# Two layers of cross attention and experts on eight cores: the own rows' router choice moved into another bank and other beats

## The chip, the cores and the metric

The kernel runs on the 8 cores of one Trainium2 chip, with the same program on each and no exchange between them. The metric is device time in microseconds (us), that of the slowest core. The tensor engine is TensorE (PE in the rows, PEld for its weight loads), VectorE is DVE, ScalarE is ACT, GpSimd is POOL, SyncE is SP; SP here only issues transfers.

## The reference

A batch of 4 sequences of 512 rows of width 128 goes through two layers. Each layer is a cross attention to a context of 154 rows and a layer of experts, both with a residual and a layer norm without weights ahead. The first experts' layer picks one of 8 experts a row, and an expert takes only the first 256 rows that chose it (over all 2048 rows in order):

```python
x = x + _L0_xattn_ref(_layernorm(x), ctx_768, ctx_768, ...)   # 16 heads of 8
x = x + _L0_ffn_ref(_layernorm(x), wg, W, b)                  # top 1 of 8, capacity 256
x = x + _L1_xattn_ref(_layernorm(x), ctx_768, ...)            # 8 heads of 64
x = x + _L1_ffn_ref(_layernorm(x), gate_w, ...)               # 4 of 16 in 2 of 4 groups, and a shared expert

logits = xt @ wg;  probs = softmax(logits);  idx = argmax(probs)
mask = one_hot(idx, E);  locations = cumsum(mask, axis=0) - mask
mask = mask * (locations < C)
gate = sum(probs * mask)
out = gate * (xt @ W[idx].T + b[idx])                         # for the rows kept
```

## The kernel before

Each core owns 256 rows (two tiles of 128). A row's place within its expert depends on the choices of all rows before it, so each core computes the first attention and the choice for all 2048 rows, and everything after that for its own 256 rows alone.

**Beats.** The first attention is 8 jobs (batch b = k // 2, half of the heads), 10 score tiles each. It is written as a loop over beats; on each engine beat t holds the instructions that the tables at the top of the file put there, in the order of the loop's body. Beats 0 to 79 each have one score product on TensorE (bank 4 or 5, two tiles in flight), and one exponential on ScalarE. Job k's maxima (TensorE products into banks 2 and 3, or 6 and 7, reduced by VectorE) stand at beats 10k-18 to 10k-9, the turning of the maxima on TensorE at 10k-7 and their negated copy on ScalarE at 10k-6 (`MAX_TURN`, `MAX_OUT`). The weighted sums of job k (`unit`, bank 1) stand at 10k+6, 10k+9 and 10k+11; ScalarE copies the result at 10k+11, TensorE turns it at 10k+13, VectorE normalises it at 10k+14. For every second job the attended rows are turned at 10k+15, copied at 10k+16 (ScalarE), and the router's logits of a batch follow at 10k+17, their copy, turning and the choice (VectorE, `first_choice`) at 10k+18 to 10k+20. Bank 0 (`MISC`) is shared by all these small products.

Within a beat TensorE takes: score, maximum, values of a batch, turning of maxima, weighted sum, turning of values, turning of attended, logits, turning of logits, then the steps of the own rows, the spreadings, the bias, the expert products, places, keys. VectorE takes: normalisation, choice of a batch, maxima, keys' copies, centring, then the own rows' steps. ScalarE takes the copies of values ahead of the exponential and all other copies behind it.

**Own rows.** Their router choice is a chain of steps: turning of the normalised rows (`OWN_TURN`, TensorE), copy (`OWN_COPY`, ScalarE), logits (`OWN_LOGIT`, TensorE), maximum and shift (`OWN_SHIFT`, VectorE), exponential (`OWN_EXP`, ScalarE), choice (`OWN_CHOICE`, VectorE, some 14 small instructions), turning of the mask (`OWN_HOT`, TensorE) and its two copies (`OWN_HOT_OUT`, ScalarE). Before, these stand at beats 63 to 71 and use banks 2 and 3, which the maxima have left by then. Then come 8 spreadings of the mask (`spread`, TensorE, banks 2 and 3), each followed by VectorE's product of the spread mask with the rows, 8 expert products into banks 6 and 7 that a bias product opens, and, for the second layer, the keys (`keys1`) and their folding with the query weights (`fold1`). `PLACES` counts the rows chosen before; `LAST_PLACES` adds the last batch and waits for its choice. After it the folds begin, and the rest of the program is the same list in both kernels.

Values of batch 3 go through bank 0 (`VALUES_AT`, `VALUES_IN`), between the negated maxima of job 6 and the turning of those of job 7.

**Line numbers in the rows.** L763 is a score, L749 a maximum, L776 a weighted sum, L797 the turning of maxima, L804 of values, L814 of the attended rows, L680 values of a batch, L823 and L826 the two parts of a batch's logits (rows and attended), L850 the own turning, L928 the own logits, L946 the bias, L950 the expert products, L711 the keys, L724 the folds. On ScalarE L502 is the exponential, L537 the copy of the weighted sum, L550 the copy of the own rows. On VectorE L1195 is the reduction of a maximum, L1206 the reciprocal of a normalisation, L1274 and L1275 the own shift.

Of the kernel before, what the change touches and what calls it, by code (L numbers as in the profile page):

```python
# [11 lines left out]
ACT = mybir.ActivationFunctionType  # L12
# [8 lines left out]
B = 4  # L21
# [50 lines left out]

VALUES_AT = {(0, 0): -17, (0, 1): -16, (1, 0): -12, (1, 1): -11, (2, 0): -6, (2, 1): -4, (3, 0): 57, (3, 1): 58}
VALUES_IN = {0: -15, 1: -10, 2: -3, 3: 60}
STATS_AT = {2: 3}
# [13 lines left out]
OWN_OUT, OWN_LN, OWN_SCALE, OWN_TURN, OWN_COPY, OWN_LOGIT, OWN_SHIFT, OWN_EXP, OWN_CHOICE, OWN_HOT, OWN_HOT_OUT = \  # L89
    37, 40, 42, 63, 64, 65, 66, 67, 68, 70, 71  # L90
EXPERT_IN, EXPERT_BIAS, EXPERT_MM = 73, 79, (79, 80, 81, 82, 85, 87, 89, 89)
KEYS1, PLACES, LAST_PLACES, CENTRE1 = 84, 85, 91, 83

# [65 lines left out]
def build(nc, x, xT, ctxT, w_kv, w_first, w_kv1, w_late, be, cf, cb, kones, out):  # L159
# [3 lines left out]
    with es:  # L163
        def sb(name, shape, dt=F32):
# [116 lines left out]
        s = {n: es.enter_context(nc.semaphore(n)) for n in (  # L281
            "ld_c0 ld_ctx ld_x0 ld_x1 ld_x2 ld_x3 ld_xr ld_wkv wk3 wq3 minus qd_sub qd_low2 q1_sub ld_wf0 ld_wf ld_wl ld_tail ld_cf0 ld_cf "
            "kd_ps kd_hi kd_lo kd_st qd_ps qd_hi qd_lo "
# [20 lines left out]
        def _(sp):  # L304
# [41 lines left out]
            for k in range(JOBS):  # L346

                b, h = k // 2, k % 2
                sp.wait_ge(s["a_neg"], k + 1)
                if k == 0:  # L350
                    sp.wait_ge(s["qst_zero"], 1)
                if k == 2:
                    sp.wait_ge(s["qst_zero_late"], 1)
                sp.dma_start(qst[KR:KM, b, 2 * h:2 * h + 2, :].rearrange("a g (t n) -> a (g t) n", t=QT), negm[:, k % 2, :])\
                    .then_inc(s["a_ng_st"], 16)

                if k < B - 1:
                    load_queries(k + 1)
                if k == 1:
                    sp.dma_start(xr[:], xT).then_inc(s["ld_xr"], 16)  # L360
                if 0 <= (part := k - 2) < WL_PARTS:
                    c = slice(part * wl_n // WL_PARTS, (part + 1) * wl_n // WL_PARTS)
                    sp.dma_start(wl[:, c], w_late[:, c]).then_inc(s["ld_wl"], 16)
                if k == WL_PARTS + 2:
                    sp.dma_start(wkv1[:], w_kv1).then_inc(s["ld_tail"], 16)
                    sp.dma_start(cbs[:], cb.bitcast(BF16)).then_inc(s["ld_tail"], 16)
                    sp.dma_start(bes[:], be).then_inc(s["ld_tail"], 16)
            sp.wait_ge(s["r3"], OT)
# [58 lines left out]
        def _(act):  # L427
# [76 lines left out]
            for beat in range(FIRST_BEAT, LAST_BEAT + 1):  # L504
# [38 lines left out]
                if (k := job_at(beat, LOGIT_OUT)) is not None and k % 2:  # L543
                    act.wait_ge(s["a_lg"], k // 2 + 1)
                    if k // 2:
                        act.wait_ge(s["a_lgT"], k // 2)
                    a.activation(lgs[:], ps[MISC][:, 0:P], ACT.Copy).then_inc(s["a_lgs"], 1)
                if beat == OWN_COPY:
                    act.wait_ge(s["ln_xT1"], 1)
                    a.activation(lnT[:, 0, :], ps[2][:, 0:OWN], ACT.Copy).then_inc(s["ln_T1"], 1)  # L550
                if beat == OWN_EXP:
# [75 lines left out]
        def _(pe):  # L627
# [38 lines left out]
            def values_in(b, half):  # L666

                if half == 0:
                    if b == 0:
                        pe.wait_ge(s["ctx_pad"], 1)  # L670
                        pe.wait_ge(s["qd_lo"], 2)
                    if b == 1:
                        pe.wait_ge(s["qd_low2"], 1)
                    if b == 2:
                        pe.wait_ge(s["v0_in"], 2)
                    if b == 3:
                        pe.wait_ge(s["a_neg"], 7)
                n = NG0 * VS
# [25 lines left out]
            def keys1():  # L704

                pe.wait_ge(s["ld_tail"], 48)
                pe.wait_ge(s["a_exp"], JT * JOBS)
                for n, bank in enumerate(K1_BANKS):
                    for r in range(2):
                        p = 2 * n + r  # L710
                        last = mm(ps[bank][:, r * NK:(r + 1) * NK], wk1[:, p * P:(p + 1) * P], ctx[0:DC, 0, :],  # L711
                                  start=True, stop=True)
                    last.then_inc(s["k1_ps"], 1)

            def fold1(p):
# [3 lines left out]
                pe.wait_ge(s["wq_centred"], 1)  # L719
                if FOLD1_BANKS[p] == 2:  # L720
                    pe.wait_ge(s["b_mx"], E0)
                if FOLD1_BANKS[p] == VALUES:
# [59 lines left out]
            def maxima_turn(k):  # L782
# [33 lines left out]

            def logits(b):
                pe.wait_ge(s["a_ate"], b + 1)
                if b == 0:
                    pe.wait_ge(s["xr_bias"], 1)  # L820

                for q in range(QT):
                    mm(ps[MISC][32 * q:32 * q + 32, 0:P], wgc[:], xr[:, (QT * b + q) * P:(QT * b + q + 1) * P],  # L823
                       start=True, stop=False)
                for q in range(QT):
                    last = mm(ps[MISC][32 * q:32 * q + 32, 0:P], wogc[:], aoT0[:, q * P:(q + 1) * P],  # L826
                              start=False, stop=True)
# [29 lines left out]
            for beat in range(FIRST_BEAT, LAST_BEAT + 1):  # L857
# [64 lines left out]
                if beat == OWN_TURN:  # L922
                    pe.wait_ge(s["a_mx"], MG * JOBS)
                    own_turn(1, 2)
                if beat == OWN_LOGIT:
                    pe.wait_ge(s["ln_T1"], 1)
                    for q in range(OT):
                        last = mm(ps[3][:, q * E0:(q + 1) * E0], lnT[:, 0, q * P:(q + 1) * P], wg, start=True, stop=True)  # L928
                    last.then_inc(s["b_lg"], 1)
                if beat == OWN_HOT:  # L930
                    pe.wait_ge(s["ld_tail"], 48)
                    pe.wait_ge(s["b_mk"], 1)
# [177 lines left out]
        def _(dve):  # L1110
# [130 lines left out]
            for beat in range(FIRST_BEAT, LAST_BEAT + 1):  # L1241
# [299 lines left out]
```

## Time and profile before

| | |
|---|---|
| median of 3 runs | 162.25 us (162.09 to 162.77) |
| profiled execution | 163.14 us |
| its span on the slowest core (core 6) | 161.3 us |
| spans of the cores | 157.0 to 161.3 us |
| TensorE busy | 146.9 us (91%) |
| VectorE busy | 106.6 us (66%) |
| ScalarE busy | 86.2 us (53%) |
| chain that ended last | TensorE 70%, VectorE 13%, transfers 7%, ScalarE 4% |

The span runs from a core's first instruction to its last; the profiled execution's time also holds what lies around it. Times in the rows count from the start of the span. Beat 52 starts at 89.65 us, beat 62 at 99.90, beat 79 at 114.90; the last places are done at 126.12.

### The profile page before, as it was taken

The page shows a single profiled execution, that of the slowest core. Times are in us where ns is not written, and L with a number is a line of the kernel's source. Part 1 is how long each engine was busy: PE and PEld are TensorE (multiplying, and loading weights), DVE is VectorE, ACT ScalarE, POOL GpSimd, SP SyncE. Part 2 cuts the span into 40 slices and gives each one's busy share as a digit, 9 for nine tenths or more (in the row PEclk, how much of TensorE's full clock was granted, in tenths as well). Part 3 has the DMA queues.
Part 4 walks back from the last instruction along what each step waited for, and adds up shares of the span by engine and source line. Part 5 has one row for each costly group of instructions (what it writes and reads, how often), then busy time and mean ns, then how long its engine had stood idle before and what let it go on. Part 6 is the DMA issues. An engine that isn't in the chain of part 4 may idle for free.

```text
span 161.3 us, 2742 instructions; the slowest of 8 cores (157.0 to 161.3 us)
## 1 busy us (share of the span) xinstructions
PE 146.9 (91%) x955; PEld 83.0 (51%) x955; DVE 106.6 (66%) x300; ACT 86.2 (53%) x189; POOL 32.1 (20%) x39
## 2 busy tenths in 40 slices
PE   7399989996998988999979999899999999999992
PEld 2144379471434334343424462433379689987782
DVE  5994773578588568597876963264447677354882
ACT  3051930238466667676656747878512449514930
POOL 8724996001800057000100000000000120001000
PEclk9969975599999999999999999999999999999999
DMA  4852130024032937404022062000000000000001
GB/s 91 218 174 67 44 66 0 4 57 140 2 83 41 333 105 251 156 0 153 0 67 90 0 181 94 4 4 0 0 0 4 0 0 0 4 0 0 2 4 33
DMA packets 7549, 9.96 MB, mean 62 GB/s; under 512 B 2056, under 2 KB 6144, under 8 KB 7408
## 3 DMA queue, kind: packets, MB, share of 16 engines
q1 hardware_dynamic: 6976, 9.33, 19.3%
q10 hardware_dynamic: 560, 0.46, 1.1%
q8 instruction: 8, 0.13, 0.3%
q14 instruction: 5, 0.04, 0.1%
HBM read 8.06 MB, written 1.67 MB: 60 GB/s over the span
## 4 chain that ended last, share of the span: by engine, by line
PE 70%; DVE 13%; DMA 7%; ACT 4%; issue 3%; SPq 1%; DVEq 0%; ACTq 0%
PE banks L776 12%; PE banks L749 9%; PE banks L763 8%; PE banks L633 4%; PE banks L680 4%; DMA asked<-negm 4%; DVE mx L1195 3%; PE banks L1076 3%; PE banks L1011 3%; PE banks L985 3%; PE banks L1105 2%; PE banks L950 2%; DMA asked<-q_parts 2%; DVE v L1158 2%; PE banks L689 2%
## 5 line engine op out<-in xcount | busy, mean ns | idle before, releaser
L1195 DVE TENSOR_REDUCE mx<-banks 128x4 f32<-128x616 f32 x64 | 49.0, 804 | 20.3 <-PE banks L749 20.0
L502 ACT ACTIVATE pt<-banks 128x512 f32<-128x512 f32 x80 | 45.3, 594 | 19.1 <-PE banks L763 18.9
L763 PE MATMUL banks<-asked,keys 128*128 128x512 f16 x80 | 29.9, 383 | 1.0 <-ACT pt L502 0.4
L749 PE MATMUL banks<-keys,asked 128*128 128x308 f16 x128 | 28.7, 315 | 2.3 <-DMA asked<-q_parts 1.2
L776 PE MATMUL banks<-pt,v 128*32 128x512 f32 x192 | 25.6, 605 | 0.0
L749 PEld LDWEIGHTS banks<-keys,asked 128*128 128x128 f16 x128 | 12.5, 107 | 14.1 <-DVE mx L1195 4.0
L763 PEld LDWEIGHTS banks<-asked,keys 128*128 128x128 f16 x80 | 8.0, 102 | 20.8 <-ACT pt L502 14.7
L417 POOL TENSOR_TENSOR rstd<-ve,consts_f 128x2 f32<-128x2 f32 x3 | 2.2, 719 | 73.4 <-DVE ve L1141 57.2
L633 PE MATMUL banks<-zeros 128*128 128x512 bf16 x36 | 11.8, 479 | 1.2 <-DVE zeros L1156 1.2
L680 PEld LDWEIGHTS banks<-wkv,ctx_wide 112*128 112x128 f32 x64 | 9.7, 229 | 0.4
L393 POOL TENSOR_SCALAR xn<-xs,mv,rstd 128x128 f32<-128x128 f32 x12 | 9.4, 793 | 0.3
L680 PE MATMUL banks<-wkv,ctx_wide 112*128 112x36 f32 x64 | 9.3, 301 | 0.0
L537 ACT ACTIVATE oT<-banks 128x512 f32<-128x512 f32 x8 | 4.8, 597 | 8.1 <-PE banks L776 8.1
L414 POOL TENSOR_SCALAR xr<-xr,w_first_s 128x2048 f32<-128x2048 f32 x1 | 5.4, 5444 | 14.2 <-DMA xr<-xT 14.2
L385 POOL TENSOR_TENSOR rstd<-ve,consts_f 128x4 f32<-128x4 f32 x4 | 4.1, 1023 | 19.5 <-DVE ve L1141 19.5
L633 PEld LDWEIGHTS banks<-zeros 128*128 128x128 bf16 x36 | 4.2, 119 | 7.1 <-issue 4.1
L776 PEld LDWEIGHTS banks<-pt,v 128*32 128x32 f32 x192 | 3.8, 108 | 6.2 <-issue 3.8
L1295 DVE TENSOR_TENSOR mxr<-banks,lnT 128x256 f32<-128x256 f32 x8 | 3.3, 422 | 5.5 <-PE banks L833 5.2
L465 ACT ACTIVATE lnT<-banks 128x512 f32<-128x512 f32 x4 | 2.4, 597 | 5.5 <-PE banks L663 5.5
L479 ACT ACTIVATE v<-banks 128x144 f32<-128x144 f32 x8 | 1.9, 302 | 6.3 <-PE banks L680 6.3
L804 PE MATMUL banks<-consts_f,oT 128*128 128x128 f32 x32 | 4.9, 276 | 0.2 <-ACT oT L537 0.2
L950 PE MATMUL banks<-w_late_s,mxr 128*128 128x128 f32 x32 | 4.9, 288 | 0.0
(208 smaller groups left out, 225.1 us busy)
## 6 DMA issues: line engine op xcount, KB each, us to landing
w_late_s<-w_late SPq DMA_DIRECT2D x4, 596.0 KB, 4.2
q_parts<-qp SPq DMA_DIRECT2D x9, 128.0 KB, 2.4
asked<-q_parts SPq DMA_DIRECT2D x6, 192.0 KB, 3.3
xs<-x SPq DMA_DIRECT2D x4, 256.0 KB, 7.5
xr<-xT SPq DMA_DIRECT2D x1, 1024.0 KB, 8.0
consts_b<-const_b SPq DMA_DIRECT2D x1, 608.0 KB
wkv<-w_kv SPq DMA_DIRECT2D x1, 451.5 KB
k_parts<-kp SPq DMA_DIRECT2D x3, 115.5 KB
```

Source lines behind the costliest of these rows:

```text
L393: g.tensor_scalar(xn[:, b, i, :], xs[:, t, :], mv[:, t, 0:1], rstd[:, t:t + 1], ALU.subtract, ALU.mult).then_inc(s["ln_xnp"], 1)
L414: g.tensor_scalar(xr[:], xr[:], bo0c, None, ALU.add).then_inc(s["xr_bias"], 1)
L502: a.activation(pt0[:, t % PT, :], ps[SCORES[t % 2]], ACT.Exp, scale=SCALE0).then_inc(s["a_exp"], 1)
L633: mm(ps[bank], zeros[:, 0:P], zeros[:], start=True, stop=True)
L680: last = mm(ps[VALUES_BANK[b]][:, w * n:(w + 1) * n], ctx_wide[:, b, WINDOW_AT[w]:WINDOW_AT[w] + P], wv0[:, WINDOWS[w][1]], start=True, st ...
L749: last = mm(ps[MAXIMA[t % 2] + r][:, 0:2 * NK], qst[:, b, g, i * P:(i + 1) * P], kst[:, key_at(b, g), r * 2 * NK:(r + 1) * 2 * NK], start= ...
L763: mm(ps[SCORES[t % 2]], kst[:, key_at(b, g), j * P:(j + 1) * P], qst[:, b, g, :], start=True, stop=True).then_inc(s["a_s"], 1)
L776: last = mm(ps[VALUES][c:c + VW, :], v0[:, k // 2, 2 * (k % 2) + g, 2 * ENTRY[j, z]:2 * ENTRY[j, z] + 2] .rearrange("p a w -> p (a w)"), p ...
L804: last = transpose(ps[VALUES][:, q * P:(q + 1) * P], oT[:, k % 2, q * P:(q + 1) * P], ident)
L950: last = mm(ps[6 + q][:, 0:D], mxr[:, e, q * P:(q + 1) * P], weT[:, e, :], start=False, stop=(e == E0 - 1))
L985: last = mm(ps[MAXIMA[n % 2] + r][:, 0:2 * NK], rows1[:, i * P:(i + 1) * P], folded[:, 2 * g + r], start=True, stop=True)
L1195: v.reduce_max(mx[:, k % 2, :, m % 2, m // 2].rearrange("p (r a) -> p r a", r=2), banks[:, at:at + 2, 0:2 * NK].rearrange("p r (a k) -> p ...
```

## The change

The own rows' turning, copy, logits, shift and exponential move from beats 63 to 67 to beats 51, 52, 56, 57 and 58, and into bank 0. The choice moves from beat 68 to 64, the mask's turning and copies from 70 and 71 to 67 and 68, the spreadings from 73 to 80 to 69 to 76. The values of batch 3 move one beat later, from 57 and 58 to 58 and 59 (copy 60 to 61). The bias moves from beat 79 to 77, the expert products from (79, 80, 81, 82, 85, 87, 89, 89) to (78, 80, 82, 84, 84, 88, 90, 90), the keys from 84 to 77 and into banks 2 and 3, the centring from 83 to 78, the places from 85 to 86. The last batch's logits go to bank 4 and are split: the part of the rows stands with the places, the attended part stays in beat 87. The constants `cbs` are loaded one job earlier and have a semaphore of their own.

```diff
-VALUES_AT = {..., (3, 0): 57, (3, 1): 58}
-VALUES_IN = {0: -15, 1: -10, 2: -3, 3: 60}
+VALUES_AT = {..., (3, 0): 58, (3, 1): 59}
+VALUES_IN = {0: -15, 1: -10, 2: -3, 3: 61}
...
 OWN_OUT, OWN_LN, OWN_SCALE, OWN_TURN, OWN_COPY, OWN_LOGIT, OWN_SHIFT, OWN_EXP, OWN_CHOICE, OWN_HOT, OWN_HOT_OUT = \
-    37, 40, 42, 63, 64, 65, 66, 67, 68, 70, 71
-EXPERT_IN, EXPERT_BIAS, EXPERT_MM = 73, 79, (79, 80, 81, 82, 85, 87, 89, 89)
-KEYS1, PLACES, LAST_PLACES, CENTRE1 = 84, 85, 91, 83
+    37, 40, 42, 51, 52, 56, 57, 58, 64, 67, 68
+EXPERT_IN, EXPERT_BIAS, EXPERT_MM = 69, 77, (78, 80, 82, 84, 84, 88, 90, 90)
+KEYS1, PLACES, LAST_PLACES, CENTRE1 = 77, 86, 91, 78
...
-K1_BANKS, FOLD1_BANKS, V1_BANKS = (4, 5), (2, 4, 5, 1), (1, 0, 1)
+K1_BANKS, FOLD1_BANKS, V1_BANKS = (2, 3), (2, 5, 4, 1), (1, 0, 1)
+LAST_LOGITS = 4
...
+                if k == WL_PARTS + 1:
+                    sp.dma_start(cbs[:], cb.bitcast(BF16)).then_inc(s["ld_cb"], 16)
                 if k == WL_PARTS + 2:
+                    sp.dma_start(bes[:], be).then_inc(s["ld_tail"], 16)
                     sp.dma_start(wkv1[:], w_kv1).then_inc(s["ld_tail"], 16)
-                    sp.dma_start(cbs[:], cb.bitcast(BF16)).then_inc(s["ld_tail"], 16)
-                    sp.dma_start(bes[:], be).then_inc(s["ld_tail"], 16)
...
                 if beat == OWN_COPY:
                     act.wait_ge(s["ln_xT1"], 1)
-                    a.activation(lnT[:, 0, :], ps[2][:, 0:OWN], ACT.Copy).then_inc(s["ln_T1"], 1)
+                    a.activation(lnT[:, 0, :], ps[MISC][:, 0:OWN], ACT.Copy).then_inc(s["ln_T1"], 1)
...
             def values_in(b, half):
                     if b == 3:
-                        pe.wait_ge(s["a_neg"], 7)
+                        pe.wait_ge(s["b_sh"], 1)
...
             def keys1():
-                pe.wait_ge(s["ld_tail"], 48)
-                pe.wait_ge(s["a_exp"], JT * JOBS)
+                pe.wait_ge(s["ld_tail"], 32)
+                pe.wait_ge(s["b_mx"], E0)
...
             def maxima_turn(k):
+                if k == 6:
+                    pe.wait_ge(s["ln_T1"], 1)
...
                 if beat == OWN_TURN:
-                    pe.wait_ge(s["a_mx"], MG * JOBS)
-                    own_turn(1, 2)
+                    pe.wait_ge(s["a_route"], 2)
+                    own_turn(1, MISC)
                 if beat == OWN_LOGIT:
                     pe.wait_ge(s["ln_T1"], 1)
+                    pe.wait_ge(s["a_neg"], 7)
                     for q in range(OT):
-                        last = mm(ps[3][:, q * E0:(q + 1) * E0], ...)
+                        last = mm(ps[MISC][:, q * E0:(q + 1) * E0], ...)
...
                 if beat == PLACES:
-                    pe.wait_ge(s["b_mx"], E0)
+                    pe.wait_ge(s["a_exp"], JT * JOBS)
+                    logits_x(B - 1, LAST_LOGITS)
+                    pe.wait_ge(s["k1_in"], 4)
```

## Rows read from the trace of the kernel before

**Rows 1.** Three stages of core 6: busy us and instructions by engine, clock, transfers

```profile
89.65:99.90 10.25, 10.04 (x76) 4.95 (x72) 7.28 (x12) 6.54 (x14) 0.00 (x0) 1.00 0.34 108
99.90:115.22 15.32, 14.19 (x99) 5.25 (x95) 6.69 (x36) 12.01 (x26) 0.00 (x0) 1.00 0.01 2
115.22:126.12 10.90, 10.52 (x106) 7.82 (x106) 5.96 (x21) 2.17 (x5) 0.00 (x0) 1.00 0.01 2
```

**Rows 2.** Timeline of TensorE, beats 53 to 57: start, length, engine, line, what

```profile
90.73 0.27 PE L797 MATMUL banks<-consts_f,mx 128*32 128x128 f32 x1
...
91.27 0.38 PE L763 MATMUL banks<-asked,keys 128*128 128x512 f16 x1
...
93.92 0.39 PE L763 MATMUL banks<-asked,keys 128*128 128x512 f16 x1
94.15 0.43 PE L749 MATMUL banks<-keys,asked 128*128 128x308 f16 x2
94.42 0.98 PE L680 MATMUL banks<-wkv,ctx_wide 112*128 112x36 f32 x8
```

**Rows 3.** Timeline of ScalarE: exponentials 52 and 53, own copy, last job's copy

```profile
90.28 1.08 ACT L502 ACTIVATE pt<-banks 128x512 f32<-128x512 f32 x2
...
102.46 0.36 ACT L550 ACTIVATE lnT<-banks 128x256 f32<-128x256 f32 x1
...
119.50 0.60 ACT L537 ACTIVATE oT<-banks 128x512 f32<-128x512 f32 x1 [3.58 <-PE banks L776]
```

**Rows 4.** Timeline of VectorE: maxima 50 to 53, normalisation 4, maximum 57, own shift

```profile
88.90 2.95 DVE L1195 TENSOR_REDUCE mx<-banks 128x4 f32<-128x616 f32 x4
91.76 0.35 DVE L1206 RECIPROCAL rec<-banks 128x32 f32<-128x32 f32 x1
...
94.61 0.80 DVE L1195 TENSOR_REDUCE mx<-banks 128x4 f32<-128x616 f32 x1 [0.63 <-PE banks L749]
...
103.66 0.17 DVE L1274 TENSOR_REDUCE col<-banks 128x2 f32<-128x16 f32 x1 [1.47 <-PE banks L928]
103.87 0.17 DVE L1275 TENSOR_TENSOR lsh<-banks,col 128x16 f32<-128x16 f32 x1
```

**Rows 5.** Timeline of TensorE: own turning and logits, score 77, sum of beat 79

```profile
101.17 0.38 PE L850 MATMUL banks<-consts_f,xn 128*128 128x128 f32 x2
101.39 0.66 PE L763 MATMUL banks<-asked,keys 128*128 128x512 f16 x2
...
103.12 0.51 PE L928 MATMUL banks<-w_first_s,lnT 128*128 128x8 f32 x4
103.48 0.38 PE L763 MATMUL banks<-asked,keys 128*128 128x512 f16 x1
...
113.82 0.39 PE L763 MATMUL banks<-asked,keys 128*128 128x512 f16 x1
...
115.22 1.06 PE L776 MATMUL banks<-pt,v 128*32 128x512 f32 x8
```

**Rows 6.** Timeline of TensorE from the bias to the first fold

```profile
116.34 0.60 PE L946 MATMUL banks<-bes,mkTf 8*128 8x128 f32 x4
...
118.36 1.07 PE L776 MATMUL banks<-pt,v 128*32 128x512 f32 x8
...
120.36 0.60 PE L804 MATMUL banks<-consts_f,oT 128*128 128x128 f32 x4
120.79 1.21 PE L711 MATMUL banks<-ctx_wide,wkv 96*128 96x154 f32 x8
121.87 0.66 PE L814 MATMUL banks<-consts_f,ao 128*128 128x128 f32 x4
...
123.23 0.43 PE L823 MATMUL banks<-xr,wgc 128*32 128x128 f32 x8
123.48 0.40 PE L826 MATMUL banks<-aoT,wogc 128*32 128x128 f32 x8
...
126.12 1.27 PE L724 MATMUL banks<-k,w_late_s 128*128 128x308 f32 x4
```

More of the change, by code:

```diff
@@ L71 @@
 MAX_TURN, MAX_OUT = -7, -6
-VALUES_AT = {(0, 0): -17, (0, 1): -16, (1, 0): -12, (1, 1): -11, (2, 0): -6, (2, 1): -4, (3, 0): 57, (3, 1): 58}
-VALUES_IN = {0: -15, 1: -10, 2: -3, 3: 60}
+VALUES_AT = {(0, 0): -17, (0, 1): -16, (1, 0): -12, (1, 1): -11, (2, 0): -6, (2, 1): -4, (3, 0): 58, (3, 1): 59}
+VALUES_IN = {0: -15, 1: -10, 2: -3, 3: 61}
 STATS_AT = {2: 3}
@@ L281, in build @@
         s = {n: es.enter_context(nc.semaphore(n)) for n in (
-            "ld_c0 ld_ctx ld_x0 ld_x1 ld_x2 ld_x3 ld_xr ld_wkv wk3 wq3 minus qd_sub qd_low2 q1_sub ld_wf0 ld_wf ld_wl ld_tail ld_cf0 ld_cf "
+            "ld_c0 ld_ctx ld_x0 ld_x1 ld_x2 ld_x3 ld_xr ld_wkv wk3 wq3 minus qd_sub qd_low2 q1_sub ld_wf0 ld_wf ld_wl ld_tail ld_cb ld_cf0 ld_cf "
             "kd_ps kd_hi kd_lo kd_st qd_ps qd_hi qd_lo "
@@ L546, in _ @@
                         act.wait_ge(s["a_lgT"], k // 2)
-                    a.activation(lgs[:], ps[MISC][:, 0:P], ACT.Copy).then_inc(s["a_lgs"], 1)
+                    a.activation(lgs[:], ps[MISC if k < JOBS - 1 else LAST_LOGITS][:, 0:P], ACT.Copy)\
+                        .then_inc(s["a_lgs"], 1)
                 if beat == OWN_COPY:
                     act.wait_ge(s["ln_xT1"], 1)
-                    a.activation(lnT[:, 0, :], ps[2][:, 0:OWN], ACT.Copy).then_inc(s["ln_T1"], 1)
+                    a.activation(lnT[:, 0, :], ps[MISC][:, 0:OWN], ACT.Copy).then_inc(s["ln_T1"], 1)
                 if beat == OWN_EXP:
@@ L719, in fold1 @@
                 pe.wait_ge(s["wq_centred"], 1)
-                if FOLD1_BANKS[p] == 2:
-                    pe.wait_ge(s["b_mx"], E0)
+                if FOLD1_BANKS[p] == SCORES[1]:
+                    pe.wait_ge(s["a_exp"], JT * JOBS)
+                if FOLD1_BANKS[p] == LAST_LOGITS:
+                    pe.wait_ge(s["a_lgs"], B)
                 if FOLD1_BANKS[p] == VALUES:
@@ L815, in attended_turn, with logits_x @@
                 last.then_inc(s["a_at"], 1)
-            def logits(b):
-                pe.wait_ge(s["a_ate"], b + 1)
+            def logits_x(b, bank):
                 if b == 0:
@@ L822, in logits, with logits_attended @@
                 for q in range(QT):
-                    mm(ps[MISC][32 * q:32 * q + 32, 0:P], wgc[:], xr[:, (QT * b + q) * P:(QT * b + q + 1) * P],
+                    mm(ps[bank][32 * q:32 * q + 32, 0:P], wgc[:], xr[:, (QT * b + q) * P:(QT * b + q + 1) * P],
                        start=True, stop=False)
+            def logits_attended(b, bank):
+                pe.wait_ge(s["a_ate"], b + 1)
                 for q in range(QT):
-                    last = mm(ps[MISC][32 * q:32 * q + 32, 0:P], wogc[:], aoT0[:, q * P:(q + 1) * P],
+                    last = mm(ps[bank][32 * q:32 * q + 32, 0:P], wogc[:], aoT0[:, q * P:(q + 1) * P],
                               start=False, stop=True)
                 last.then_inc(s["a_lg"], 1)
+            def logits(b):
+                if b < B - 1:
+                    pe.wait_ge(s["a_ate"], b + 1)
+                    logits_x(b, MISC)
+                    logits_attended(b, MISC)
+                else:
+                    logits_attended(b, LAST_LOGITS)
             def spread(e):
@@ L922, in _ @@
                 if beat == OWN_TURN:
-                    pe.wait_ge(s["a_mx"], MG * JOBS)
-                    own_turn(1, 2)
+                    pe.wait_ge(s["a_route"], 2)
+                    own_turn(1, MISC)
                 if beat == OWN_LOGIT:
                     pe.wait_ge(s["ln_T1"], 1)
+                    pe.wait_ge(s["a_neg"], 7)
                     for q in range(OT):
-                        last = mm(ps[3][:, q * E0:(q + 1) * E0], lnT[:, 0, q * P:(q + 1) * P], wg, start=True, stop=True)
+                        last = mm(ps[MISC][:, q * E0:(q + 1) * E0], lnT[:, 0, q * P:(q + 1) * P], wg, start=True, stop=True)
                     last.then_inc(s["b_lg"], 1)
                 if beat == OWN_HOT:
-                    pe.wait_ge(s["ld_tail"], 48)
+                    pe.wait_ge(s["a_mx"], MG * JOBS)
+                    pe.wait_ge(s["ld_cb"], 16)
                     pe.wait_ge(s["b_mk"], 1)
@@ L942, in _ @@
                 if beat == EXPERT_BIAS:
-                    pe.wait_ge(s["ld_tail"], 48)
+                    pe.wait_ge(s["ld_tail"], 32)
                     pe.wait_ge(s["ld_wl"], 16 * WL_PARTS)
@@ L955, in _ @@
                 if beat == PLACES:
-                    pe.wait_ge(s["b_mx"], E0)
+                    pe.wait_ge(s["a_exp"], JT * JOBS)
+                    logits_x(B - 1, LAST_LOGITS)
+                    pe.wait_ge(s["k1_in"], 4)
                     mm(loc, before, mko[:], start=True, stop=False, skip_group_check=True)
@@ L1272, in _ @@
                     dve.wait_ge(s["b_lg"], 1)
-                    lg = ps[3][:, 0:OT * E0].rearrange("p (t e) -> p t e", e=E0)
+                    lg = ps[MISC][:, 0:OT * E0].rearrange("p (t e) -> p t e", e=E0)
                     c(v.reduce_max(col[:], lg, AX))
```

## The prediction

> **What bounds the kernel now.** I read the cores first: all eight run the same program, the spans differ by where a core waits early on, and the granted clock is full in every stage the change touches, so nothing here hangs on the clock. Then the table by stage [rows 1], cut where the work changes hands: beats 52 to 61, beats 62 to the start of the last but one weighted sum in beat 79, from there to the last places, and (not shown) the rest. TensorE is busy 10.04 of 10.25 us, then 14.19 of 15.32, then 10.52 of 10.90. VectorE and ScalarE have room in all three. TensorE takes its instructions in the written order, so the time here is TensorE's work plus its waits, and the change removes no matmul. It can win only the waits: at most 0.21, 1.13 and 0.38 us by these rows. After the last places the list is the same in both kernels and TensorE runs on from the fold at 126.12, so I ask one question: when does that fold start?
>
> Third the timelines of TensorE, ScalarE and VectorE, read by starts. A matmul's row is longer than what it costs the next one: the four matmuls of the own logits [rows 5] have a row of 0.51 us, and the score behind starts 0.36 after them. The Trainium skill (Perfetto Trace Analysis, Identifying the Most-Contended Engine) likewise says that matmul busy time misjudges a pipelined engine; by row lengths the logits would cost 0.51, by starts 0.36, and I use starts.
>
> **Beats 51 to 61: what moves in.**
> 1. The turning of the own rows goes from beat 63 to the end of beat 51. Its two transposes cost 101.39 - 101.17 = 0.22 us [rows 5]. The new wait for the choice of batch 1 is over by then, since that choice ends before VectorE's four maxima that begin at 88.90 [rows 4].
> 2. The copy of the turned rows goes to ScalarE's beat 52, behind that beat's exponential, and now the turning of job 6's maxima (beat 53) waits for it, since both use bank 0. Of the two exponentials that begin at 90.28 and last 1.08 together [rows 3] the first hands on after about 0.49, so the copy runs from 90.77, and at 0.36 [rows 3] it ends at 91.13. Passing it on, TensorE turns the maxima at about 91.20 instead of 90.73 [rows 2]: 0.47 late, 0.22 of it from step 1. Behind the waiting instruction stand job 4's turning, scores 54 and 55; score 56 waits for exponential 54, which comes as much later. Bounds: 0.22 if the copy were covered, 0.47 if not. I take 0.47.
> 3. The own logits in beat 56: 103.48 - 103.12 = 0.36 [rows 5]. Score 57 is now 0.83 late.
> 4. The values of batch 3 move from beats 57 and 58 to 58 and 59, in bank 0, and wait for VectorE's shift. The shift stands in VectorE's beat 57, written behind that beat's maximum. Let M be the start of TensorE's maximum 57. VectorE takes it at M + 0.46 (94.61 - 94.15) and needs 0.80 [rows 2, 4]; the shift's two steps add 0.21 + 0.17 [rows 4] and some 0.06 to be seen: M + 1.70. TensorE needs only 0.27 for the maximum, 0.23 for score 58 and 0.27 for maximum 58 [rows 2] and stands ready at M + 0.77. Wait: 0.93. Everything on TensorE stands behind it: the values, score 59, the sum of beat 59. ScalarE has nothing to do meanwhile and its exponential of the own logits waits for the same shift; no cover is left. Bounds: nothing if the shift came ahead of the maximum, 0.93 as written. I take 0.93, because VectorE is seen to hold ready work behind earlier work: job 4's reciprocal, whose input TensorE had finished before it started score 54 at 91.27, starts at 91.76, just when the maxima ending at 88.90 + 2.95 let go [rows 2, 4].
>
> The Trainium skill (TensorE: Matmul & The Clock Gate, Architectural detail, on queue depths) says the same of VectorE, a strict first-in-first-out queue, and this trace agrees with that 91.76; by a queue that could pass the maximum the wait would be 0.93 - 0.80 = 0.13.
>
> Sum of this stage: 0.47 + 0.36 + 0.93 = **+1.76 us**.
>
> **Beats 62 to 79.**
> Out go the own turning and logits: -0.58, the first also because the negated maxima, for which the turning of batch 2 waits, follow score 64 by the same steps. In come two more spreadings (eight, six before), the bias products (beat 77), the keys (beat 77) and expert product 0 (beat 78). Three scores and two spreadings take 115.22 - 113.82 = 1.40 [rows 5]; at 0.23 a score a spreading costs at most 0.36, and as some of that is the change from score to spreading I take 0.25: +0.50. The bias has a row of 0.60 [rows 6] whose end overlaps the next: 0.55, and the same for an expert product, which is also four matmuls of this width. The keys: 121.87 - 120.79 = 1.08 [rows 6]. Together 0.50 + 0.55 + 1.08 + 0.55 = 2.68.
> Some of it fills waits. The stage has 1.13 us of them [rows 1]; the spreadings in beats 69 to 73 now stand where TensorE waited for job 6's sum and for the mask's copy, but the waits of beats 63 to 65 have nothing new in them. I take 0.60, bounds nothing and 1.13. The bias, the keys and product 0 stand where TensorE had no wait, and the exponentials that the keys hold back are needed only by the sum of beat 81. The choice itself (VectorE, beat 64, after normalisation 5) and the mask's turning cost nothing: VectorE is busy 6.69 of 15.32 us [rows 1]; were that cover gone, the mask's turning would wait for at most the choice.
> Sum: 2.68 - 0.58 - 0.60 = **+1.50 us**, from +0.97 to +2.10.
>
> **From the sum of beat 79 to the fold.** Before: 126.12 - 115.22 = 10.90 [rows 5, 6], of which the sum of beat 81 starts only at 118.36, behind spreadings, bias and products. After: that of beat 79 takes 1.06 (its row [rows 5]), product 1 takes 0.55, then the one of beat 81. From there a chain: ScalarE's copy starts 119.50 - 118.36 = 1.14 later and lasts 0.60 [rows 3, 6], so the turning is free at 1.75; turning to turning of the attended 121.87 - 120.36 = 1.51; from there to logits 123.23 - 121.87 = 1.36; and from the attended part, as its x part is out of the way, to the fold 126.12 - 123.48 = 2.64. Chain 7.26. The products left (2, then 3 and 4, places, 5, then 6 and 7) fit: the tightest gap is 1.51, holding four transposes (120.79 - 120.36 = 0.43) and two products (1.10). Keys and places need nothing from the chain. Total 1.06 + 0.55 + 7.26 = 8.87: **-2.03 us**. If each of four fillings came 0.2 late, -1.23.
>
> The rest costs nothing: the constants load earlier on a queue that is otherwise empty for ten beats, so the loads behind it and the next negated maxima find it free; were that cover gone, job 6's first score would wait for a transfer. Banks of keys and folds only swap names, with their waits long over. VectorE's centring moves ahead of normalisation 7, behind the keys' copies, in idle time.
>
> **Sum.** 1.76 + 1.50 - 2.03 = +1.23 us. The profiled execution, 163.14 with a span of 161.3, would become 164.4 with 162.5. It lies 0.9 above the median of the runs, so for the median: 162.25 + 1.23 = **163.5**. About 0.5%, 0.8 us, is what a measurement of this kernel can tell from no change.
>
> **Rivals.**
> *The shift does not hold TensorE* (not slower). If it is done by M + 0.77, 0.93 goes: +0.30, 162.55. For it: VectorE is idle ahead of maximum 57. Against it: the written order, and the logits come only one beat earlier. It decides as soon as more than 0.45 of the 0.93 is gone. Chance 0.20.
> *ScalarE sets beats 62 to 79* (faster, at the border). It is busy 12.01 of 15.32 us [rows 1]; if scores wait for exponentials anyway, the 2.68 hides and only -0.58 stays: 1.76 - 0.58 - 2.03 = -0.85, 161.4. Against it: TensorE's 14.19 leave 1.13. Chance 0.09.
> *The chain at the end is held by its fillings*: -1.23 in place of -2.03, and no wait refilled in beats 62 to 79 (+2.10): 1.76 + 2.10 - 1.23 = +2.63, 164.9. One gap is as short as what fills it. Chance 0.06.
> *The parts cancel*: beats 62 to 79 take the full 1.13 and the copy of step 2 is covered: 1.51 + 0.97 - 2.03 = +0.45, 162.7. Chance 0.07.
> Forecast: 0.58.
>
> **How the numbers follow.** Faster 0.10 (the second rival and a little of the first), same 0.28 (the first, the fourth and the low end of the forecast), slower 0.62. The likeliest case alone runs from 163.0 to 164.1. The range goes from 161.9, which leaves out the faster rival, to 164.5, which leaves out most of the third.
>
> **What would show it.** Right: a TensorE wait of about 0.9 us before the values of batch 3, put down to the shift; the turning of job 6's maxima 0.5 us later after score 52 than now; keys and bias between scores 77 and 78, with some 3 us from score 77 to the sum of beat 79 instead of 1.40; and the fold some 8.9 us after that sum's start instead of 10.90. Wrong: no wait at the values, or a stage from score 62 to that sum that stays near 15.3.

## The result and the profile after

The changed kernel takes 164.09 us (median of 7 runs, 163.15 to 164.79), the kernel before in the same rounds 162.32 (162.09 to 163.01). The ratio is 1.009, with a 95% interval of 1.0055 to 1.0124: by this ratio slower by 1.46 us, where 1.23 was forecast (163.5); the two medians lie 1.77 us apart. The profiled execution took 164.25 us with a span of 162.5.

To compare the stages without the cores' different waits early on, times are counted below from the start of the weighted sum of beat 51 (88.65 us before, 88.18 after on the slowest core), the last instruction ahead of the first moved one. The table by stage of the changed kernel, slowest core (core 1), is cut as [rows 1]: at the end of that sum (score 52 follows it before, the own turning now), at score 62, at the sum of beat 79 and at the first fold; columns as there:

```profile
89.18:101.47 12.29, 11.07 (x81) 5.73 (x78) 7.67 (x14) 6.97 (x16) 0.00 (x0) 1.00 0.13 39
101.47:118.07 16.60, 16.04 (x111) 7.08 (x107) 8.37 (x39) 11.82 (x24) 0.00 (x0) 1.00 0.01 2
118.07:127.00 8.93, 8.46 (x89) 5.50 (x88) 3.94 (x16) 2.11 (x5) 0.00 (x0) 1.00 0.01 2
```

Against 10.25, 15.32 and 10.90 in [rows 1]: +2.04, +1.28 and -1.97, in all +1.35 us up to the first fold. In the first stage TensorE now has 12.29 - 11.07 = 1.22 us without work, where it had 0.21.

TensorE's timeline in the first stage, which answers to [rows 2] (L867 own turning, L804 turning of maxima, L768 score, L754 maximum, L946 own logits, L683 values):

```profile
89.18 0.44 PE L867 MATMUL banks<-consts_f,xn 128*128 128x128 f32 x2
89.45 0.38 PE L768 MATMUL banks<-asked,keys 128*128 128x512 f16 x1
...
90.89 0.27 PE L804 MATMUL banks<-consts_f,mx 128*32 128x128 f32 x1 [0.31 <-ACT lnT L553]
...
94.08 0.61 PE L946 MATMUL banks<-w_first_s,lnT 128*128 128x8 f32 x4
94.54 0.38 PE L768 MATMUL banks<-asked,keys 128*128 128x512 f16 x1
94.76 0.42 PE L754 MATMUL banks<-keys,asked 128*128 128x308 f16 x2
95.02 0.38 PE L768 MATMUL banks<-asked,keys 128*128 128x512 f16 x1
95.24 0.43 PE L754 MATMUL banks<-keys,asked 128*128 128x308 f16 x2
96.37 1.08 PE L683 MATMUL banks<-wkv,ctx_wide 112*128 112x36 f32 x8 [0.70 <-DVE lsh L1296]
97.28 0.39 PE L768 MATMUL banks<-asked,keys 128*128 128x512 f16 x1
```

Both new waits are there by name. The turning of job 6's maxima waits for the own copy (ACT lnT), and the values of batch 3 wait for the own shift (DVE lsh): by starts 96.37 - (95.24 + 0.27) = 0.86 us. ScalarE and VectorE show what the two wait for; they answer to [rows 3] and [rows 4]:

```profile
89.87 0.60 ACT L504 ACTIVATE pt<-banks 128x512 f32<-128x512 f32 x1
90.36 0.38 ACT L553 ACTIVATE lnT<-banks 128x256 f32<-128x256 f32 x1
90.63 0.60 ACT L504 ACTIVATE pt<-banks 128x512 f32<-128x512 f32 x1
```

```profile
95.22 0.80 DVE L1216 TENSOR_REDUCE mx<-banks 128x4 f32<-128x616 f32 x1 [1.23 <-PE banks L754]
95.94 0.17 DVE L1295 TENSOR_REDUCE col<-banks 128x2 f32<-128x16 f32 x1
96.14 0.17 DVE L1296 TENSOR_TENSOR lsh<-banks,col 128x16 f32<-128x16 f32 x1
```

The copy stands behind exponential 52, the shift behind maximum 57, for which VectorE sat idle for 1.23 us, while the own logits had been under way since 94.08. The last two stages on TensorE, which answer to [rows 5] and [rows 6] (L781 weighted sum, L965 bias, L714 keys, L969 expert product, L811 turning of values, L821 of the attended rows, L857 last places, L729 fold):

```profile
114.99 0.39 PE L768 MATMUL banks<-asked,keys 128*128 128x512 f16 x1
115.31 0.71 PE L965 MATMUL banks<-bes,mkTf 8*128 8x128 f32 x4
115.94 1.31 PE L714 MATMUL banks<-ctx_wide,wkv 96*128 96x154 f32 x8
117.09 0.38 PE L768 MATMUL banks<-asked,keys 128*128 128x512 f16 x1
117.31 0.60 PE L969 MATMUL banks<-w_late_s,mxr 128*128 128x128 f32 x4
117.76 0.38 PE L768 MATMUL banks<-asked,keys 128*128 128x512 f16 x1
118.07 1.07 PE L781 MATMUL banks<-pt,v 128*32 128x512 f32 x8
...
119.70 1.07 PE L781 MATMUL banks<-pt,v 128*32 128x512 f32 x8
...
121.49 0.66 PE L811 MATMUL banks<-consts_f,oT 128*128 128x128 f32 x4
...
123.05 0.65 PE L821 MATMUL banks<-consts_f,ao 128*128 128x128 f32 x4
...
126.88 0.26 PE L857 MATMUL banks<-mkr,consts_b 128*128 128x16 bf16 x4 [0.38 <-DVE mkr L1248]
127.00 1.28 PE L729 MATMUL banks<-k,w_late_s 128*128 128x308 f32 x4
```

From score 77 to the sum of beat 79 it is 3.08 us instead of 1.40, and from there to the sum of beat 81 1.63 instead of 3.14. From that sum to the first fold it is 127.00 - 119.70 = 7.30 us instead of 7.76.

### The profile page after: what moved, and what is told of

It is laid out like the page before. It is cut to its first block, busy times and chain, and to the rows that moved or that the text cites. A ratio compares the mean times of both kernels' runs of the same rounds, so it can differ in the third digit from the quotient of the medians.

```text
span 162.5 us, 2745 instructions; the slowest of 8 cores (158.6 to 162.5 us)
## 1 busy us (share of the span) xinstructions
PE 147.9 (91%) x955; PEld 83.4 (51%) x955; DVE 106.7 (66%) x300; ACT 86.5 (53%) x189; POOL 32.1 (20%) x39
## 4 chain that ended last, share of the span: by engine, by line
PE 75%; DVE 13%; ACT 3%; DMA 3%; issue 2%; SPq 1%; DVEq 0%; ACTq 0%
PE banks L781 14%; PE banks L768 9%; PE banks L754 9%; DVE mx L1216 4%; PE banks L636 4%; PE banks L683 4%; PE banks L1097 3%; PE banks L1032 3%; PE banks L1006 3%; PE banks L1126 2%; PE banks L692 2%; DMA asked<-q_parts 2%; PE banks L811 2%; PE banks L969 2%; DVE v L1179 2%
## 5 line engine op out<-in xcount | busy, mean ns | idle before, releaser
L754 PE MATMUL banks<-keys,asked 128*128 128x308 f16 x128 | 28.7, 315 | 2.3 <-DMA asked<-q_parts 1.2
L768 PE MATMUL banks<-asked,keys 128*128 128x512 f16 x80 | 30.2, 383 | 0.5 <-DVE ao L1231 0.2
L781 PE MATMUL banks<-pt,v 128*32 128x512 f32 x192 | 25.6, 605 | 0.0
L754 PEld LDWEIGHTS banks<-keys,asked 128*128 128x128 f16 x128 | 12.6, 107 | 14.1 <-DVE mx L1216 3.6
L768 PEld LDWEIGHTS banks<-asked,keys 128*128 128x128 f16 x80 | 8.0, 101 | 17.7 <-ACT pt L504 11.9
L683 PEld LDWEIGHTS banks<-wkv,ctx_wide 112*128 112x128 f32 x64 | 9.6, 229 | 1.4 <-DVE lsh L1296 1.0
L683 PE MATMUL banks<-wkv,ctx_wide 112*128 112x36 f32 x64 | 9.4, 303 | 0.7 <-DVE lsh L1296 0.7
L781 PEld LDWEIGHTS banks<-pt,v 128*32 128x32 f32 x192 | 3.8, 108 | 6.3 <-issue 4.1
L969 PEld LDWEIGHTS banks<-w_late_s,mxr 128*128 128x128 f32 x32 | 4.1, 191 | 1.9 <-issue 1.9
L811 PE MATMUL banks<-consts_f,oT 128*128 128x128 f32 x32 | 4.9, 276 | 0.1
```

Source lines behind the costliest of these rows:

```text
L683: last = mm(ps[VALUES_BANK[b]][:, w * n:(w + 1) * n], ctx_wide[:, b, WINDOW_AT[w]:WINDOW_AT[w] + P], wv0[:, WINDOWS[w][1]], start=True, st ...
L754: last = mm(ps[MAXIMA[t % 2] + r][:, 0:2 * NK], qst[:, b, g, i * P:(i + 1) * P], kst[:, key_at(b, g), r * 2 * NK:(r + 1) * 2 * NK], start= ...
L768: mm(ps[SCORES[t % 2]], kst[:, key_at(b, g), j * P:(j + 1) * P], qst[:, b, g, :], start=True, stop=True).then_inc(s["a_s"], 1)
L781: last = mm(ps[VALUES][c:c + VW, :], v0[:, k // 2, 2 * (k % 2) + g, 2 * ENTRY[j, z]:2 * ENTRY[j, z] + 2] .rearrange("p a w -> p (a w)"), p ...
L811: last = transpose(ps[VALUES][:, q * P:(q + 1) * P], oT[:, k % 2, q * P:(q + 1) * P], ident)
L969: last = mm(ps[6 + q][:, 0:D], mxr[:, e, q * P:(q + 1) * P], weT[:, e, :], start=False, stop=(e == E0 - 1))
```

## Experiments

All ratios are to the kernel before, run in the same rounds. As a stage's length in a profile is far steadier than a whole time (each of the stretches below is the same within 0.03 us on all eight cores of a kernel, but for the cores whose clock fell), each run is also read by its stages on its slowest core, in us from start to start. The last stretch ends where the core issues its last transfer. In the run with front and spreadings and in the last one, the clock of the slowest core fell in the first stretch:

| kernel | sum of beat 51 to turning of job 7's maxima | to sum of beat 79 | to last places | to the issue of the last transfer | in all |
|---|---|---|---|---|---|
| before | 11.69 | 14.88 | 10.68 | 33.19 | 70.44 |
| changed | 13.73 | 16.16 | 8.81 | 33.30 | 72.00 |
| shift in beat 56 | 12.77 | 16.15 | 8.82 | 33.28 | 71.02 |
| and copy in beat 51 | 12.29 | 16.15 | 8.82 | 33.28 | 70.54 |
| front alone | 13.73 | 14.09 | 10.68 | 33.18 | 71.68 |
| front and spreadings | 15.30 | 14.48 | 10.26 | 33.18 | 73.22 |
| own steps in waits | 11.93 | 13.98 | 10.68 | 33.18 | 69.77 |
| own steps in waits, new end | 11.93 | 16.93 | 8.82 | 33.30 | 70.98 |
| and fold ahead | 11.92 | 16.94 | 8.78 | 32.89 | 70.53 |
| own steps in waits, fold ahead | 11.93 | 13.98 | 10.69 | 32.87 | 69.47 |
| shift in beat 58 | 16.01 | 16.16 | 8.82 | 33.30 | 74.29 |

**The shift ahead of the maximum.**

```diff
-    37, 40, 42, 51, 52, 56, 57, 58, 64, 67, 68
+    37, 40, 42, 51, 52, 56, 56, 57, 64, 67, 68
```

> The changed kernel with one edit: the own shift stands in VectorE's beat 56, so ahead of maximum 57, and its exponential in ScalarE's beat 57. Theory (the shift behind the maximum holds TensorE): the wait before the values of batch 3, 0.70 us in the changed kernel's profile and 0.86 by starts, is gone, maximum 57 on VectorE is hardly later, and the time falls by about 0.9 us, from 1.009 of the kernel before to 1.0035. Rival (the wait is only handed on, as TensorE meets the next wait for ScalarE or VectorE the earlier): the stretch from the weighted sum of beat 51 to score 62 shortens, the one behind it grows by as much, and the ratio stays at 1.008 to 1.009.

Measured: 162.90 us, ratio 1.003 (1.0002 to 1.0058). The first stretch fell from 13.73 to 12.77 us and no other stretch grew by more than 0.01. In its VectorE timeline the shift stands where VectorE sat idle, and the next maxima (the row of two) come right behind it:

```profile
94.27 0.17 DVE L1295 TENSOR_REDUCE col<-banks 128x2 f32<-128x16 f32 x1 [0.74 <-PE banks L946]
94.47 0.17 DVE L1296 TENSOR_TENSOR lsh<-banks,col 128x16 f32<-128x16 f32 x1
94.76 1.51 DVE L1216 TENSOR_REDUCE mx<-banks 128x4 f32<-128x616 f32 x2
```

The wait was not handed on; the shift one beat earlier was worth 0.96 us: the wait of 0.86, and 0.10 on the first half of the values, which here, behind a maximum, takes 95.85 - 95.04 = 0.81 to the next score, behind the wait 97.28 - 96.37 = 0.91. The rival of the prediction, that the shift does not hold TensorE, falls with it.

**The copy ahead of the exponential, too.**

```diff
-    37, 40, 42, 51, 52, 56, 56, 57, 64, 67, 68
+    37, 40, 42, 51, 51, 56, 56, 57, 64, 67, 68
```

> As the run with the shift in beat 56, and besides the copy of the own rows stands in ScalarE's beat 51, ahead of exponential 52. Theory (the copy behind an exponential holds the turning of job 6's maxima): the 0.31 us wait before that turning goes, another 0.3 to 0.4 us with it, ratio 1.001 to 1.002. Rival: exponentials 52 and 53 come 0.27 later instead and score 54 or 56 waits for them as long, ratio as without this edit, 1.0035.

Measured: 162.55 us, ratio 1.0001 (0.9972 to 1.003); the first stretch fell by another 0.48 us. TensorE's timeline has no wait ahead of the turning of job 6's maxima (L804, 128*32) any more; it starts 89.97 - 87.74 = 2.23 us after the sum of beat 51, in the changed kernel 90.89 - 88.18 = 2.71:

```profile
87.74 1.07 PE L781 MATMUL banks<-pt,v 128*32 128x512 f32 x8
88.74 0.44 PE L867 MATMUL banks<-consts_f,xn 128*128 128x128 f32 x2
...
89.97 0.27 PE L804 MATMUL banks<-consts_f,mx 128*32 128x128 f32 x1
90.08 0.60 PE L811 MATMUL banks<-consts_f,oT 128*128 128x128 f32 x4
90.52 0.38 PE L768 MATMUL banks<-asked,keys 128*128 128x512 f16 x1
```

With both waits gone the change makes no difference that the times show (+0.10 us in the stages): these two positions are its loss.

**The front alone.** The kernel before with the own steps in bank 0, values of batch 3 at 58, 59 and 61, and

```diff
-    37, 40, 42, 63, 64, 65, 66, 67, 68, 70, 71
+    37, 40, 42, 51, 52, 56, 57, 58, 68, 70, 71
```

> The kernel before with the first part of the change alone: turning, copy, logits, shift and exponential of the own rows at beats 51 to 58 in bank 0, values of batch 3 one beat later; choice and everything behind it stay where they were. Theory (the stage up to score 62 loses some 2 us, of which 0.6 to 0.8 come back in beats 62 to 79, where the own matmuls and the wait for the mask are gone): ratio 1.007 to 1.009, so this part alone makes the loss. Rival (the own matmuls only change place, and the loss comes from the keys and the bias between the scores): ratio 1.000 to 1.003.

Measured: 163.84 us, ratio 1.0095 (1.0059 to 1.0131). The first stretch is that of the full change, 13.73, and the second is 0.79 us shorter than before. In the stages +1.24 us: the front alone makes most of the loss.

**Front, choice and spreadings, but the old end.** The run above, and

```diff
-    37, 40, 42, 51, 52, 56, 57, 58, 68, 70, 71
-EXPERT_IN, EXPERT_BIAS, EXPERT_MM = 73, 79, (79, 80, 81, 82, 85, 87, 89, 89)
+    37, 40, 42, 51, 52, 56, 57, 58, 64, 67, 68
+EXPERT_IN, EXPERT_BIAS, EXPERT_MM = 69, 79, (79, 80, 81, 82, 85, 87, 89, 89)
```

> The kernel before with the first part of the change and the choice at beat 64, mask at 67 and 68, spreadings at 69 to 76; bias, expert products, keys, centring, places and the last batch's logits stay where they were. Theory (by the sums of the prediction bias, keys and product 0 cost 2.2 us where they now stand and save 1.6 at the end): leaving them out of beats 77 and 78 is faster than the full change by some 0.6 us, ratio 1.005 to 1.006. Rival (the new end is the part of the change that gains): slower than the full change, ratio 1.010 or more.

Measured: 163.86 us, ratio 1.0098 (1.0057 to 1.0138): by the time this is inconclusive, since it leaves the full change's 1.009 inside and neither expectation clearly out. The stages say more. The slowest core of this profile lost 1.57 us in the first stretch to a fall of the clock (last section), which its seven other cores do not have (11.02 to 11.03 us between the two turnings of maxima on those, as in the front alone, against 12.60). Without it the sum is 71.65. So the early spreadings give back at the end what they cost in the score beats (+0.39 and -0.42 against the front alone), and the new end, the full change against this run, costs 1.68 us in front of the sum of beat 79 and 0.12 behind the last places, and gives 1.45 between: 0.35 us lost, by one profile each. The 1.68 is less than bias, keys and product 0 take: beats 77 and 78 have lost their two spreadings, but in this run TensorE waits for an exponential ahead of score 79 instead, and in the changed kernel it does not:

```profile
115.30 0.39 PE L763 MATMUL banks<-asked,keys 128*128 128x512 f16 x1 [0.47 <-ACT pt L502]
```

**The own steps in TensorE's waits.** The kernel before, with only these numbers changed:

```diff
-    37, 40, 42, 63, 64, 65, 66, 67, 68, 70, 71
+    37, 40, 42, 62, 62, 64, 65, 66, 67, 70, 71
```

> The kernel before with the own steps moved by a beat or so into waits that TensorE already has there: turning at beat 62, ahead of the wait for job 5's copied sum, copy at ScalarE's 62, logits at 64, ahead of the wait for the negated maxima, shift, exponential, choice at 65, 66, 67; mask, spreadings and end as before. Theory (TensorE's work is the same, so time falls only where a wait is filled: 0.22 + 0.36, and the 0.2 us wait for the mask): stretch from score 62 to the sum of beat 79 shorter by 0.4 to 0.7 us, ratio 0.9955 to 0.9975. Rival (exponentials come later by the own copy and the waits only change place): ratio 1.000.

Measured: 161.77 us, ratio 0.998 (0.995 to 1.0009), not clear of no change; by the stages -0.67 us, within what was expected. The turning costs 0.24 in the first stretch and the second is 0.90 shorter.

**The same, with the new end.** The changed kernel with the own steps back in their old banks and the values of batch 3 back in their old beats, and

```diff
-    37, 40, 42, 51, 52, 56, 57, 58, 64, 67, 68
-EXPERT_IN, EXPERT_BIAS, EXPERT_MM = 69, 77, (78, 80, 82, 84, 84, 88, 90, 90)
-KEYS1, PLACES, LAST_PLACES, CENTRE1 = 77, 86, 91, 78
+    37, 40, 42, 62, 62, 64, 65, 66, 66, 68, 69
+EXPERT_IN, EXPERT_BIAS, EXPERT_MM = 70, 77, (78, 80, 82, 84, 84, 88, 90, 90)
+KEYS1, PLACES, LAST_PLACES, CENTRE1 = 78, 86, 91, 79
```

> The changed kernel with the own steps at beats 62 to 66 in their old banks instead of 51 to 58, values of batch 3 back at 57 and 58, mask at 68, spreadings at 70 to 77, keys at 78. Theory (the front lost some 2 us, and the end, bias and keys between the scores cost 0.4 us more than they give): stretch up to score 62 as in the kernel before, and in all 0.2 to 0.4 us slower than the run with the own steps in waits and the old end, so ratio 0.998 to 1.000. Rival (the new end gains as soon as the front is right): faster than that run, ratio 0.994 or less.

Measured: 162.80 us, ratio 1.0054 (1.0024 to 1.0084). Slower than the run above by 1.21 us in the stages, far more than the 0.2 to 0.4 expected; the stretch to the sum of beat 79 is 2.95 longer and the end only 1.86 shorter. Most of it is a wait that this run's own numbers made: the mask's turning, moved from beat 70 to 68, stands there ahead of its input, and TensorE waits for the choice, which it does neither in the run above nor in the changed kernel:

```profile
105.25 0.27 PE L950 MATMUL banks<-consts_b,mko 128*8 128x128 bf16 x2 [1.01 <-DVE mko L1308]
```

Without these 1.01 us some 0.2 would be left, an estimate from the two figures and near what was expected; the run itself does not give the price of the new end.

**The first fold ahead of the last places**, on the run above, with the x part of the last logits moved from the places to beat 82:

```diff
                 if beat == LAST_PLACES:
+                    fold1(0)
                     places(B - 1).then_inc(s["b_loc"], 1)
...
+                if beat == 82:
+                    pe.wait_ge(s["a_exp"], JT * JOBS)
+                    logits_x(B - 1, LAST_LOGITS)
...
-            fold1(0)
             fold1(1)
-            own_turn(2, 0)
             fold1(2)
+            own_turn(2, 0)
             fold1(3)
```

> As the run with the own steps in waits and the new end, and besides the x part of the last logits stands at beat 82, in the wait ahead of the last turning of values, the first fold ahead of the last places, in TensorE's wait for the last choice, and the third fold ahead of the turning of the rows. Theory: the two waits of about 0.25 and 0.4 us are filled, 0.4 to 0.7 us less, ratio 0.994 to 0.997. Rival (the chain through the last choice, the kept gates and the rows sets the first scores of the second layer, whatever TensorE does meanwhile): less than 0.2 us.

Measured: 162.34 us, ratio 0.9985 (0.9954 to 1.0016). Behind the last places -0.41 us, as expected; the x part gave only 0.04. From the sum of beat 81 to the turning of values it is 120.08 - 118.29 = 1.79 us, as in the changed kernel, so the wait that it filled was not TensorE's to shorten; and where it had stood, ahead of the attended part, TensorE now waits for ScalarE's copy of the attended rows:

```profile
122.99 0.43 PE L833 MATMUL banks<-aoT,wogc 128*32 128x128 f32 x8 [0.35 <-ACT aoT L544]
```

**The own steps in waits and the fold ahead**, on the kernel before: the numbers of the first run with the own steps in TensorE's waits, and the folds' order just shown, without the x part.

> The kernel before with the own steps in waits and, as the only other edit, the first fold ahead of the last places and the third ahead of the turning of the rows. Theory: 0.3 to 0.5 us less than with the own steps alone, ratio 0.992 to 0.995, the fastest so far. Rival (the chain behind the last choice sets the time): as with the own steps alone, 0.996 to 0.9975.

Measured: 161.40 us, ratio 0.9942 (0.9907 to 0.9978), -0.97 us in the stages: faster than both kernels. The first fold fills the wait for the last choice; its row ends against the last places, which have no idle time in front any more:

```profile
122.87 1.06 PE L950 MATMUL banks<-w_late_s,mxr 128*128 128x128 f32 x8
123.76 0.69 PE L724 MATMUL banks<-k,w_late_s 128*128 128x308 f32 x2
124.31 0.26 PE L840 MATMUL banks<-mkr,consts_b 128*128 128x16 bf16 x4
124.42 1.28 PE L724 MATMUL banks<-k,w_late_s 128*128 128x308 f32 x4
125.57 0.59 PE L850 MATMUL banks<-consts_f,xs 128*128 128x128 f32 x2
```

**The wait doubled.** The changed kernel, with

```diff
-    37, 40, 42, 51, 52, 56, 57, 58, 64, 67, 68
+    37, 40, 42, 51, 52, 56, 58, 59, 64, 67, 68
```

> The changed kernel with the suspected wait made longer: the own shift stands in VectorE's beat 58, behind maxima 57 and 58, its exponential in ScalarE's beat 59; nothing else moves. Theory (the values of batch 3 wait for the shift, and a longer wait costs as much more): one more reduction of 0.75 us, so the wait before the values grows from 0.86 to about 1.6 us by starts, ratio 1.013 to 1.015. In the changed kernel's profile one core of eight fell to half the clock, 1.2 GHz, about 2.5 us after this wait, for 3 us that cost it 1.6 us; if the wait and the thin stretch behind it are what lets the clock fall, more than one core does so here, and the ratio comes nearer to 1.018. Rival (that fall was chance, and has nothing to do with the wait): no core, or one, falls there again.

Measured: 167.53 us, ratio 1.037 (1.0282 to 1.0457), far above both expectations. On the one core whose clock stayed up (core 5) the stretch between the turnings of job 6's and job 7's maxima is 11.73 us against 11.02 in the changed kernel: 0.71 for one more reduction, as expected. On five cores it is 13.3, on two 14.9. The slowest core's TensorE:

```profile
94.67 0.42 PE L754 MATMUL banks<-keys,asked 128*128 128x308 f16 x2
96.50 1.08 PE L683 MATMUL banks<-wkv,ctx_wide 112*128 112x36 f32 x8 [1.41 <-DVE lsh L1296]
...
98.55 1.72 PE L781 MATMUL banks<-pt,v 128*32 128x512 f32 x8
100.20 0.61 PE L768 MATMUL banks<-asked,keys 128*128 128x512 f16 x1
100.60 0.72 PE L754 MATMUL banks<-keys,asked 128*128 128x308 f16 x2
```

The same weighted sum that takes 1.07 us elsewhere takes 1.72, a score's row 0.61 instead of 0.38. Against the changed kernel this core lost 2.28 us in the first stretch, 0.71 by the reduction and 1.57 by the clock. The profiled execution took 165.94 us; the rest of the way to the median of 167.53 is in no trace that was kept.

## Why the prediction was right, and where it missed

**Beats 51 to 61: +1.76 forecast, +2.04 measured.** The mechanism stands, both waits and what they wait for; the sizes are off. The wait at the values was 0.86 for 0.93. The turning of maxima came 0.63 us later behind the sum of beat 51 in place of 0.47 (behind score 52 it is 0.36 later, where 0.5 was named as the sign): exponential 52 started 0.06 later behind that sum (89.87 - 88.18 against 90.28 - 88.65), the copy took 0.38 for 0.36, and from its end to the turning it was 90.89 - 90.74 = 0.15 where the sum had 0.07. The own logits cost 94.54 - 94.08 = 0.46, not 0.36. What was left out is that the first half of the values costs more behind the wait than behind a maximum: 0.91, where the kernel before took 95.22 - 94.42 = 0.80 to the next score. These four make +0.30 of a miss of 0.28.

The Trainium skill (TensorE: Matmul & The Clock Gate, Architectural detail, on queue depths) has VectorE as a strict first-in-first-out queue. The trace after and the run with the shift in beat 56 agree: with the same instructions and the shift written ahead of the maximum the 0.96 us are gone.

**Beats 62 to 79: +1.50 forecast, +1.28 measured.** From score to score, against the kernel before, the four terms are these. The own steps' leaving gave 0.57 by score 66, for 0.58. The filled waits gave 0.79 for 0.60, in the places that were named: 0.21 where TensorE had waited for the mask (scores 70 to 71, 0.53 for 0.74) and 0.58 around the turning of job 6's sum (scores 73 to 74, 0.97 for 1.55). The spreadings cost 0.36 for 0.50: 0.96 between scores 67 and 73, apart from those 0.21, less 0.60 for the two that have left beats 77 and 78 (a score with a spreading takes 0.53 there, one without 0.23). Bias, keys and product 0 cost 2.28 for 2.18: from score 77 to the sum of beat 79 it is 1.68 us longer, although these two spreadings are gone. Each term is a size that missed by 0.2 or less.

**From the sum of beat 79 to the fold: -2.03 forecast, -1.97 measured.** The chain has the forecast links: 121.49 - 119.70 = 1.79 for 1.75, then 1.56 for 1.51. All fillings fit, and the rival of late fillings falls.

**Behind the last places** the sum put nothing, as both kernels have the same list there. The changed kernel took 0.11 us longer from there to the last transfer (33.30 for 33.19; to the last places its chain gave -1.87, to the fold -1.97), the other kernels with the new end and the old order of the folds 0.09 to 0.11, those with the old end nothing. It arises in the folds: from the first fold to the first product of the second layer it is 129.73 - 127.00 = 2.73 us instead of 128.64 - 126.12 = 2.52, 0.21 more, of which 0.10 had been gained ahead of the first fold. The folds' banks and their waits, the one difference in the list, were not tried alone; the cause stays open.

The sum of the stages is +1.56 by the profile, +1.23 forecast, +1.46 (0.89 to 2.01) by the time. The misses are +0.28, -0.22, +0.06 and, behind the first fold, +0.21; the first two cancel in the main, and that the total lies as near as it does is luck to that extent. Of the rivals, the shift that does not hold TensorE and the late fillings are refuted, and so is ScalarE as the bound of beats 62 to 79, though ScalarE held TensorE for 0.47 in the run without the new end; the parts cancel only when both front positions are mended, ratio 1.0001. That nothing hangs on the clock held on the slowest core, with a granted clock of 1.00 in all three stages, and not on core 4 (last section).

## What to carry to other kernels

Where one engine takes its instructions in a written order and is nearly always busy, moving its work gains no more than the waits that it fills; count those before anything is moved, and put the moved work exactly in front of them (0.9942 here, with numbers and four lines). For each new wait ask what is written ahead of the awaited instruction on its own engine: both losses came from a short step queued behind a long one of the same beat, and one beat earlier each was free. Ask of the moved step, too, whether its own input is there: the mask's turning, two beats earlier, waited 1.01 us. And a stage's length between two instructions, compared on all cores, decides what whole times with intervals of 0.4% can't.

## What the runs showed of the chip that was not expected

A short wait of TensorE can cost its clock. In the changed kernel seven cores take 11.02 to 11.03 us between the turnings of job 6's and job 7's maxima, at a granted clock of 1.00 (2.4 GHz) on the slowest; core 4 fell to 0.50 (1.2 GHz, from 96.30 to 99.60 us) there. Its table in four stretches, columns as in [rows 1]; the first holds the wait for the shift:

```profile
92.00:94.00 2.00, 1.30 (x10) 0.66 (x9) 1.25 (x4) 1.25 (x3) 0.00 (x0) 1.00 0.75 225
94.00:96.00 2.00, 2.00 (x21) 1.93 (x25) 0.51 (x1) 0.65 (x2) 0.00 (x0) 1.00 0.03 8
96.00:99.50 3.50, 3.50 (x15) 0.80 (x15) 0.80 (x1) 1.35 (x4) 0.00 (x0) 0.53 0.01 2
99.50:102.00 2.50, 2.42 (x17) 0.92 (x16) 0.80 (x1) 1.50 (x4) 0.00 (x0) 0.97 0.00 0
```

Ahead of the fall TensorE waited 0.70 us and then ran the small values' products, with weight loads under way in 1.93 of 2.00 us. The fall made the stretch between the turnings of maxima 12.60 us instead of 11.03. The same happened on one core of eight in the run with front and spreadings and on none with the front alone, which have the same wait: 2 cores of 24 at a wait of 0.86 us. With the wait at 96.50 - (94.67 + 0.27) = 1.56 us it happened on seven of eight, twice as long on two of them (cores 0 and 7, where the first half of the values is slow already, 1.60 and 1.52 us for 1.08), and in the seven kernels without this wait on none of 56 in this stretch. So the wait brings it on, and the longer one far more often; what besides the wait decides it on a core was not tried. The core that fell in the profile of the changed kernel was not the slowest; how much of the 1.46 us such falls add in the other executions can't be read.
